# Three reorderings between an attention and its experts: copies, low halves and accumulations in another order

### Which function is being tuned?

```python
x = x + tanh(g_xattn) * attention(layernorm(x), ctx)
h = layernorm(x)
weights = router(h @ Wr)                       # zone test, ranks of 8 logits, two sums
gate, up = h @ Wg[e], h @ Wu[e]                # 8 experts, F = 256
gate[:2] += (h @ Ga) @ Gb; up[:2] += (h @ Ua) @ Ub     # low-rank factors, rank 64
mid = silu(gate) * up
out = mid @ Wd[e];  out[:2] += (mid @ Da) @ Db
x = x + tanh(g_ffn) * sum_e weights[e] * out[e]
```

### Which lines change?

On ScalarE the copy of the second factor product of pair 0 stands ahead of the second SiLU. On VectorE the low halves of step 1 and the low half of the last transpose stand ahead of the router's ranks; the third step's first product stands ahead of the router's sums; the second product and the placing of the logits stand ahead of the router's total, and the first accumulations stand behind the low halves of step 2. TensorE's and GpSimd's lists, and every instruction itself, are as they were.

```diff
@@ ScalarE @@
             router_exps(0, B - TG, 0, 0)
             low_rank_evac(0, 0)
+            low_rank_evac(0, 1)
             silu(0, 1)
-            low_rank_evac(0, 1)
             mid_high(0, 0, 0)
@@ VectorE @@
             mid_product(1, 1)
-            router_ranks(0, B - TG, 0)
             mid_low(1, 0, 1)
             mid_low(1, 1, 1)
             h2_low(PAIRS - 1)
+            router_ranks(0, B - TG, 0)
+            mid_product(2, 0)
             router_sums(0, B - TG, 0, 0)
-            mid_product(2, 0)
             logits_evac(NG - 1)
-            router_total(0, B - TG, 0, 0)
-            accumulate(0, EXPERT[0], 0, 0)
             mid_product(2, 1)
             logits_place(NG - 1)
+            router_total(0, B - TG, 0, 0)
             mid_low(2, 0, 0)
             mid_low(2, 1, 0)
+            accumulate(0, EXPERT[0], 0, 0)
             accumulate(1, EXPERT[0], 1, 1)
```

### Where does the old version spend its time?

The page is one execution under the profiler, slowest core; times in us unless marked ns, Lnnn a source line. Parts: engine busy times, 40 slices in busy tenths (PEclk is TensorE's granted clock), DMA queues, the critical chain, the costliest instruction groups (busy, mean ns, idle before and its releaser), DMA issues.

```text
span 461.1 us, 11325 instructions
## 1 busy us (share of the span) xinstructions
PE 434.5 (94%) x4376; PEld 356.5 (77%) x4376; DVE 299.6 (65%) x565; ACT 216.2 (47%) x375; POOL 207.9 (45%) x228
## 2 busy tenths in 40 slices
PE   2886999999999999989999999999999999999996
PEld 1764677777776666767888988889888898888986
DVE  7967699999999874446564644546445454454545
ACT  4574588887777785743523223232232322322321
POOL 7663888777875542685271070150240460550000
PEclk9998599999999999999999999999999999999999
DMA  8623022021021300030001010020010000000022
GB/s 220 220 77 134 2 71 72 4 72 51 26 70 49 97 2 1 2 136 2 1 1 68 1 54 15 1 68 1 0 68 0 0 0 0 1 1 0 1 92 91
DMA packets 18452, 20.48 MB, mean 44 GB/s; under 512 B 5096, under 2 KB 17128, under 8 KB 18408
## 3 DMA queue, kind: packets, MB, share of 16 engines
q1 hardware_dynamic: 15912, 19.45, 12.8%
q10 hardware_dynamic: 2496, 0.41, 0.5%
HBM read 11.30 MB, written 2.10 MB: 29 GB/s over the span
## 4 chain that ended last, share of the span: by engine, by line
PE 74%; DVE 15%; issue 5%; POOL 4%; ACT 1%; DMA 1%; SPq 0%; DVEq 0%; POOLq 0%
PE PS L1298 61%; DVE MX L1005 6%; PE PS L1426 4%; PE PS L1384 3%; PE PS L1410 2%; DVE SM L997 1%; DVE X L1029 1%; PE PS L1443 1%; DVE ST L1036 1%; PE PS L1325 1%; DVE SM L1000 1%; DMA QK<-Q 1%; PE PS L1437 1%; POOL H L428 1%; DVE ST L907 1%
## 5 line engine op out<-in xcount | busy, mean ns | idle before, releaser
L1190 DVE TENSOR_TENSOR SM<-SM,PS 128x512 f32<-128x512 f32 x64 | 43.8, 687 | 107.1 <-PE PS L1298 63.3
L845 ACT ACTIVATE SM<-PS 128x512 f32<-128x512 f32 x64 | 38.2, 599 | 140.6 <-PE PS L1298 140.5
L1298 PE MATMUL PS<-H2H,WH 128*128 128x512 f32 x256 | 100.5, 393 | 0.0
L1298 PE MATMUL PS<-H2L,WH 128*128 128x512 f32 x256 | 100.0, 391 | 0.0
L1298 PE MATMUL PS<-H2H,WL 128*128 128x512 f32 x256 | 99.9, 390 | 0.0
L1005 DVE TENSOR_REDUCE MX<-PS 128x8 f16<-128x1024 f32 x64 | 77.7, 1214 | 13.0 <-PE PS L1384 12.8
L694 ACT ACTIVATE E<-PS 128x1024 f32<-128x1024 f32 x64 | 65.5, 1023 | 24.6 <-PE PS L1410 23.4
L1298 PE MATMUL PS<-WH,MH 128*128 128x256 f32 x256 | 71.7, 280 | 0.7 <-DVE LG L1061 0.7
L1298 PE MATMUL PS<-WL,MH 128*128 128x256 f32 x256 | 71.6, 280 | 0.0
L1298 PE MATMUL PS<-WH,ML 128*128 128x256 f32 x256 | 71.4, 279 | 0.0
L453 POOL TENSOR_SCALAR WH<-WS 128x512 fp32r<-128x512 f32 x18 | 26.9, 1492 | 70.3 <-PE PS L1298 69.7
(11 more groups left out here) (170 smaller groups left out, 686.8 us busy)
## 6 DMA issues: line engine op xcount, KB each, us to landing
WS<-in_Wexp SPq DMA_DIRECT2D x8, 768.0 KB, 4.4
QK<-Q SPq DMA_DIRECT2D x24, 128.0 KB, 2.1
QK<-K SPq DMA_DIRECT2D x21, 128.0 KB, 2.1
out<-X SPq DMA_DIRECT2D x8, 256.0 KB, 2.2
X<-in_x SPq DMA_DIRECT2D x3, 512.0 KB, 5.7
CTX<-in_ctxT SPq DMA_DIRECT2D x1, 768.0 KB, 5.9
X<-in_x SPq DMA_DIRECT2D x2, 256.0 KB, 3.6
QK<-MT SPq DMA_DIRECT2D x32, 4.0 KB
```

Of the source, the lines that this page charges most:

```text
L845: nc.scalar.activation(SIL[:, c, :], PS[:, c, :], ACT.Silu).then_inc(silu_done, 1)
L1190: nc.vector.tensor_tensor(MID[:, c, :], SIL[:, c, :], PS[:, 2 + c, :], ALU.mult).then_inc(m_done, 1)
L1298: last = mm(dst, s, m, start=n == 0, stop=n == len(ops) - 1)
```

### What were the times without the change?

| | |
|---|---|
| median of 3 runs | 465.6 us (464.38 to 466.38) |
| profiled execution | 462.94 us, span 461.1 us |
| TensorE matmul busy | 434.5 us, 94% of the span |
| VectorE, ScalarE, GpSimd busy | 299.6, 216.2, 207.9 us |
| granted TensorE clock, mean | 0.985 of full speed |
| chain that ended last, by engine | TensorE 74%, VectorE 15%, issue 5%, GpSimd 4% |

### What happened to the run time?

Run time went down by 0.54%.

The kernel with the change took 462.28 us (median of 8 runs, 461.07 to 464.35), the kernel before, run beside it, 465.25 us. The ratio of the runs is 0.9946, 95% interval [0.9927, 0.9965]: 0.54%, or about 2.5 us, faster. The two medians alone lie 2.97 us apart; both figures are within the interval, 1.6 to 3.4 us.

What follows compares the result with a forecast made beforehand. TensorE was taken to set the pace, idling three times for other engines: 1.4 + 0.7 + 0.6 = 2.7 us, plus about 0.1 us restart each, less 0.2, gives 2.8 off 465.6: 462.8 us, range 461.8 to 464.0.

Steps and rivals of the forecast that it cites:

- the time passes to the end whole: After 260 us the experts' matmuls run back to back, other engines idle behind them, so saved waits should reach the end whole.
- Faster by over 0.5%: Outcome for the whole kernel, given a chance of 0.68, against 0.29 for within 0.5% and 0.03 for slower.
- The copy of the second factor product ahead of the SiLU: ScalarE, pair 0: made at 193.40 us, it would end near 192.2, before TensorE asks, removing a 0.6 us wait.
- The SiLU behind it: ScalarE's second SiLU, after the moved copy: to come 0.6 us later, at about 193.5 us.
- nothing new waits: After the later SiLU its product comes about 194.2 to 194.9 us; TensorE reads that bank about an us later.
- The low half of the last transpose ahead of the ranks: VectorE: made near 203.3 us instead of 206.02, ready for TensorE near 204.5, removing a 1.4 us wait.
- a restart: TensorE's restart at each of the three removed waits, claimed to save about 0.1 us each beyond the wait.
- The placing of the logits ahead of the first accumulations: VectorE: last logits placed near 209.3 us instead of 214.28, TensorE needing them near 211.6; removes a 0.7 us wait.
- the logits' copy, now behind the router's sums: At the router's transposes: the copy, coming after the sums, may cost TensorE 0.2 us.
- The mechanism named as the way to a slower kernel: Router's chain on GpSimd slips some 3 us; logits copy, transposes and next columns stand behind its sums: about 467.0 us.
- The first accumulations: VectorE, moved behind the placing: to start at about 212.4 us against 212.11, their bank wanted near 217.
- The sum itself: Three waits, 1.4 + 0.7 + 0.6 = 2.7 us, plus about 0.1 us restart each, less 0.2: 2.8 us off 465.6.

### Why was the prediction right, and where its steps missed?

The main cause of the gain: TensorE, which sets the end, stood still three times behind the attention, for 0.57, 1.35 and 0.65 us: for the copy of the second factor product, for the low half of the last transpose, and for the placing of the last logits. The change takes all three waits away and makes one of 0.54 us. All times here are counted from a common mark, the start of the last four transposes of the attention's output, since the two traces differ by 2.13 us before it. From there the down matmuls of step 1 begin 2.51 us sooner, and the last matmul of the kernel 2.54 us sooner, which agrees with the ratio 0.9946. After the down matmuls TensorE waits for no other engine in either kernel, so the time passes to the end whole, as forecast.

- Forecast 462.8 us (461.8 to 464.0), 2.8 us less than before; measured 462.28 us beside 465.25. "Faster by over 0.5%" came true by little: 0.54%, with an interval from 0.35 to 0.73%.
- The copy of the second factor product ahead of the SiLU was forecast to save 0.6 us; TensorE started its next factor products 0.65 us sooner. The SiLU behind it slipped by 0.48 us (0.6 forecast). No matmul waited for it, but "nothing new waits" was wrong: VectorE's low halves of step 0 slipped with it, and a GpSimd instruction ahead of the tie mask was held up beside them for 0.74 us in place of 0.47.
- The low half of the last transpose ahead of the ranks was forecast to save 1.4 us and a restart; TensorE gained 1.53 us there.
- The placing of the logits ahead of the first accumulations was to save 0.7 us and a restart; it came 24.2 us behind the mark in place of 29.1, and TensorE gained 0.91 us there.
- The step that was mis-sized: the logits' copy, now behind the router's sums, was put at 0.2 us of waiting for TensorE's transposes; it was 0.54, and TensorE lost 0.57 us there from start to start. The prediction had the ranks start where they did before. They started 1.02 us later: 0.27 us of it from the held-up instruction just named, and 0.75 us because VectorE's low halves now run while GpSimd builds the tie mask and sums it. Both read two SBUF tensors, and they slowed each other: VectorE's pair took 2.94 us for 1.35, GpSimd's two 2.28 and 2.17 us for 1.86 and 1.84. With the low halves alone put behind the ranks again all four durations came back, the wait fell to 0.19 us, and the kernel took 461.75 us (ratio to before 0.9934, too near the change's 0.9946 to part the two). From the mark to the last matmul it was 0.34 us shorter than with the whole change. The mechanism named as the way to a slower kernel, GpSimd's chain slipping, did occur, but with 1.0 us at the ranks and 1.4 us at the router's weights, and not 3. The first accumulations, which read these weights, started 1.36 us later where 0.3 us had been forecast; TensorE didn't wait for them.
- The restarts were mis-sized the other way: forecast 0.3 us for the three, measured 0.52 (3.09 us gained at the three places, for 2.57 us of waits). That the sum came within 0.3 us of the 2.54 us measured is in part luck: this miss of 0.2 us took back over half of the one at the transposes.
- The sum itself was right only for the three together. It priced each wait as if it could be sold alone. With the placing put back behind the accumulations, and the other two parts kept, the kernel took 466.99 us, slower than before (464.32 us beside it, ratio 1.0048): TensorE got there sooner and waited 2.88 us for the logits, which hung on GpSimd's router weights, and a stretch at the lower clock behind that wait cost 1.54 us more. The placing alone gave 0.93 us from the mark to the last matmul. With the copy alone undone this stretch was 0.36 us longer than with the whole change, not 0.65, because the wait at the transposes went away in exchange.

The Trainium skill, page "SBUF — State Buffer", section "Who interferes with whom", says that a "DVE instruction with two SBUF inputs contends with a GpSimd instruction that reads SBUF"; its section "Summary: rules for kernel authors" says that of two such instructions the one issued second is blocked until the first is done. The trace agrees: GpSimd's mask multiply started 0.11 us behind the first low half (0.69 us) and was 0.42 us longer than before, the second low half took 2.33 us and ended at 205.30 us, 0.55 us behind that multiply's end at 204.75, about one uncontended subtraction; and the low half with one operand in PSUM was not slowed.

### What carries over to other kernels?

When the engine that sets the end waits several times in a row, first find whether the last wait hangs on a chain that doesn't move: until that one is untied, what the earlier waits give up is only waited for later, and part of a change can be slower than none of it. Before filling VectorE's idle time, look at what GpSimd does in it: a VectorE subtraction of two SBUF tensors and a GpSimd instruction that reads SBUF took turns here, and the slot wasn't as empty as the busy rows said. Moving an instruction on a third engine can shift such a meeting, as the copy on ScalarE did. Compare stretches from a common mark beside the spans, since here the traces differed by 2.1 us ahead of the changed part, nearly as much as the change gave.

### What was not expected of the hardware?

- Two subtractions of 128x512 on VectorE, 0.69 us each, took 2.94 us as a pair beside GpSimd's tensor-tensor instructions, and 3.86 us in the kernel with the copy undone, where both of them, and not only the second, started behind one that was already running.
- GpSimd's side needs no second tensor for it: before the change, its comparison of one 128x96 tensor took 0.76 us beside two low halves, and 0.46 us in the kernel with the change, where only a product with one operand in PSUM ran beside it. The rows before and after:

```profile
205.00 0.76 POOL L582 TENSOR_SCALAR RT<-RT 128x96 f32<-128x96 f32 x1 [1.15 <-DVE RT L1160]
208.15 0.46 POOL L582 TENSOR_SCALAR RT<-RT 128x96 f32<-128x96 f32 x1 [1.15 <-DVE RT L1160]
```

- A single wait of 2.88 us in the middle of dense matmuls was followed by a granted clock of 0.50 (1.2 GHz) for about 3.4 us, and cost 1.54 us on top of itself; the waits of 1.35 us and less in the other kernels were followed by no fall of the clock. The matmuls of 256 columns came every 0.21 us in place of 0.12. What exactly made the clock fall wasn't tried.
